# Last stage of a decoder kernel: one loop over all sets of heads instead of two phases for each pair of items

**Profile.** One profiled execution on the slowest core, in us unless ns is written; L12 is line 12 of the kernel. 1 busy time (PEld: TensorE's weight loads), 2 busy tenths in 40 slices (PEclk: granted clock), 3 DMA queues, 4 the chain that ended last, 5 costly groups with the idle time before them and its releaser, 6 DMA issues.

```text
span 1726.7 us, 29693 instructions
## 1 busy us (share of the span) xinstructions
PE 1408.6 (82%) x11984; PEld 1000.1 (58%) x11984; DVE 1260.4 (73%) x2443; ACT 895.2 (52%) x1801; POOL 310.3 (18%) x261
## 2 busy tenths in 40 slices
PE   4486999999877777978955779999997877689696
PEld 2455777777665444544434467777776644454453
DVE  1867899999866768376367779999997576863944
ACT  3453677777635520533563547777775535125144
POOL 0030444143321100000001234343233121000000
PEclk9797999999998967989977979999999888689798
DMA  9800111111000000000000001111110000000000
GB/s 301 246 25 2 52 43 44 32 41 30 23 9 3 7 1 1 1 1 1 1 24 1 1 25 45 40 44 37 34 29 23 1 1 1 1 1 1 1 1 25
DMA packets 79064, 51.82 MB, mean 30 GB/s; under 512 B 5968, under 2 KB 76521, under 8 KB 78672
## 3 DMA queue, kind: packets, MB, share of 16 engines
q1 hardware_dynamic: 74832, 41.82, 8.2%
q0 software_dynamic: 4096, 8.11, 1.7%
HBM read 19.20 MB, written 31.00 MB: 29 GB/s over the span
## 4 chain that ended last, share of the span: by engine, by line
PE 57%; DVE 35%; ACT 4%; issue 2%; DMA 1%; SPq 1%; POOL 0%; DVEq 0%; POOLq 0%
DVE arena L1922 8%; PE PS L804 7%; PE PS L1033 6%; DVE arena L1756 4%; PE PS L1061 4%; PE PS L763 3%; PE PS L747 3%; PE PS L791 3%; DVE xs L1446 2%; DVE stats L1428 2%; PE PS L812 2%; DVE arena L1558 2%; PE PS L1051 2%; PE PS L843 2%; DVE arena L1556 2%
## 5 line engine op out<-in xcount | busy, mean ns | idle before, releaser
L1405 ACT ACTIVATE arena<-PS 128x512 f32<-128x512 f32 x256 | 133.4, 626 | 256.0 <-PE PS L1033 256.0
L1958 DVE SCALAR_TENSOR_TENSOR arena<-PS,r_w,arena 128x128 f32<-128x128 f32 x224 | 63.5, 343 | 159.2 <-PE PS L1061 159.2
L1007 PE MATMUL PS<-arena 32*128 32x256 f32 x1024 | 99.1, 517 | 57.2 <-DVE arena L1922 46.2
L1922 DVE TENSOR_REDUCE arena<-PS 128x8 f32<-128x2048 f32 x64 | 142.3, 2284 | 0.3
L2040 POOL TENSOR_SCALAR arena<-arena 128x512 f32<-128x512 f32 x56 | 83.2, 1485 | 322.7 <-ACT arena L1262 322.7
L804 PE MATMUL PS<-arena 128*128 128x128 f32 (+1 forms) x1024 | 127.9, 278 | 12.8 <-DVE arena L1756 12.8
L804 PEld LDWEIGHTS PS<-arena 128*128 128x128 f32 x1024 | 119.1, 191 | 25.0 <-DVE arena L1756 24.8
L1981 POOL TENSOR_TENSOR arena<-arena,consts 128x512 f32<-128x512 f32 x16 | 24.7, 1542 | 509.2 <-ACT arena L1158 509.2
L1007 PEld LDWEIGHTS PS<-arena 32*128 32x128 f32 x1024 | 61.1, 244 | 93.9 <-DVE arena L1922 77.5
L1033 PE MATMUL PS<-arena 32*128 32x256 f32 x1024 | 102.1, 400 | 15.3 <-ACT arena L1405 8.4
L1756 DVE TENSOR_TENSOR arena<-PS,consts 128x1024 f32<-128x1024 f32 x64 | 78.4, 1224 | 41.8 <-PE PS L791 41.8
(11 more groups left out here) (268 smaller groups left out, 3501.0 us busy)
## 6 DMA issues: line engine op xcount, KB each, us to landing
sent<-zero SPq DMA_DIRECT2D x8, 1024.0 KB, 10.3
made<-zero SPq DMA_DIRECT2D x8, 1024.0 KB, 10.3
made<-arena SPq DMA_DIRECT2D x60, 128.0 KB, 1.8
arena<-sent SPq DMA_DIRECT2D x52, 128.0 KB, 2.1
weights<-w_pack SPq DMA_DIRECT2D x1, 3592.0 KB, 11.4
x_in<-x SPq DMA_DIRECT2D x8, 256.0 KB, 6.1
out<-xs SPq DMA_DIRECT2D x8, 256.0 KB, 2.4
consts<-const_pack SPq DMA_DIRECT2D x1, 1320.0 KB, 13.4
```

Of the source, the lines that this page charges most:

```text
L1007: mm = pe.matmul(bank(j, h)[:, t * T:(t + 1) * T], lhsT=m_Q[j][lanes, q, at:at + P], rhs=m_K[j][lanes, q, b * T:(b + 1) * T], start=True, ...
L1405: act.activation(m_P[j][:, 4 * (n % 2) + h].rearrange("p k t -> p (k t)"), bank(j, h), ACT.Exp, scale=float(SD) ** -0.5).then_inc(*S[f"m_e ...
L1922: v.tensor_reduce(mx.rearrange("p t h -> p h t"), four, AX.X, ALU.max, negate=True).then_inc(*S[f"m_max_read{j}"].up(pn))
```

**Starting point.**

- time, median of 3 runs: 1728.72 us (1728.33 to 1731.74)
- the profiled execution, its own time: 1728.5 us
- its span: 1726.7 us
- PE busy: 1408.6 us, 82%
- DVE busy: 1260.4 us, 73%
- ACT busy: 895.2 us, 52%
- POOL busy: 310.3 us, 18%
- mean granted TensorE clock: 0.9 of full speed

**Reference program.**

```python
q, k, v = split(x @ W_qkv + b_qkv)               # 16 heads of 8
a = softmax(q @ k.T / sqrt(8)) @ v               # per batch row, 256 x 256 per head
w = softmax over the 2 best of (x @ W_gate + b_gate)
m = sum over e of w[e] * (x @ W_experts[e] + b_experts[e])
out = layernorm(x + a + m)                       # as the kernel adds it up
```

**Patch.** The pairs are gone. After an opening that handles queries, keys, gates and the maxima of the first four sets of item 0, one loop runs over the 32 sets of a round. Step g issues on TensorE the scores of set g+1, the first half (two heads) of the maxima product of set g+4, the product with the values of set g, one 512-column expert product (half of a tile's eight experts), the second half of the maxima product, and then, in even steps, the four transposes of a quad's maxima, in odd steps (from item 1 on) the four transposes that bring one tile of the previous item's heads back to tokens. Banks 0 to 3 hold scores, bank 4 the product with the values, bank 5 in turn the expert product, the transposed maxima, the tile of heads and the values of the next item, and banks 6 and 7 the half product of the maxima. VectorE follows with two 128 x 1024 reductions, four expert sums, and in turn the masked addition of the maxima or the division of a tile. The masks of queries and keys are both made by ScalarE now. The maxima go into the old input tile instead of a zeroed one, and a mask is applied when they are added. GpSimd clears the spare columns of the values and adds the two expert sums. The gates of all four items are ranked in one go. The diff, cut to its core (the removed lines are in the listing above; a semaphore's `.at(now, n)` waits for its n-th rise of the round):

```diff
# PSUM banks and the tile of the maxima
+        spare_bank = PS[:, 5, :]
+        def maxima_of(quad):
+            return xs[:, quad % 2]
+        def max_banks(s):
+            return PS[:, 4:6, :] if s < 2 * AHEAD and s % 2 else PS[:, 6:8, :]
...
# TensorE
+            def heads_step(now, g):
+                i, n, m = g // SETS, g % SETS, g + AHEAD
+                if g + 1 < ALL_SETS:
+                    scores(now, g + 1)
+                if m < ALL_SETS:
+                    max_scores(now, 2 * m)
+                attend(now, g)
+                moe_step(now, g)
+                if m < ALL_SETS:
+                    max_scores(now, 2 * m + 1)
+                if n % 2 == 0 and g // 2 + 1 < ALL_QUADS:
+                    pe.wait_ge(*S["m_moe_sum"].at(now, 4 * (g + 1)))
+                    rows_of_maxima(now, g // 2 + 1)
+                if n % 2 and i:
+                    pe.wait_ge(*S["m_moe_sum"].at(now, 4 * (g + 1)))
+                    pe.wait_ge(*S["m_quad_kept"].at(now, QUADS * i))
+                    tokens_first(i - 1, n // 2, spare_bank).then_inc(*S["m_heads"].up(now))
+                if n == 5 and i + 1 < ITEMS:
+                    if i:
+                        pe.wait_ge(*S["m_attention"].at(now, TILES * (i - 1) + n // 2 + 1))
+                    else:
+                        pe.wait_ge(*S["m_moe_sum"].at(now, 4 * (g + 1)))
+                    values(now, i + 1, spare_bank)
+            def max_scores(now, s):
+                m, two = s // 2, (2 * (s % 2), 2 * (s % 2) + 1)
+                i, q, b = m // SETS, m % SETS // IB, m % IB
+                j = i % 2
+                pe.wait_ge(*S["m_QK"].at(now, QUADS * i + q + 1))
+                if s >= 2 * AHEAD:
+                    pe.wait_ge(*S["m_max_read"].at(now, s))
+                elif s >= 2:
+                    pe.wait_ge(*S["m_max_read"].at(now, s - 1))
...
+                    for h in two:
...
+                        mm = pe.matmul(max_banks(s)[:, h % 2, t * T:(t + 1) * T], lhsT=m_Q[j][lanes, q, at:at + P],
...
+                mm.then_inc(*S["m_max_scores"].up(now))
+            def rows_of_maxima(now, quad):
+                pe.wait_ge(*S["m_max_read"].at(now, 2 * AHEAD if quad == 0 else 4 * (quad + 1)))
+                for t in tiles:
+                    mm = pe.transpose(spare_bank[:, t * P:(t + 1) * P], maxima_of(quad)[:, t], ident)
+                mm.then_inc(*S["m_mxT"].up(now))
+            def scores(now, g):
+                i, q, b = g // SETS, g % SETS // IB, g % IB
+                j = i % 2
+                pe.wait_ge(*S["m_q_less"].at(now, QUADS * i + q + 1))
...
+                    if g > 0:
+                        pe.wait_ge(*S["m_exp"].at(now, 4 * (g - 1) + two[1] + 1))
...
+                            mm = pe.matmul(PS[:, h, k * T:(k + 1) * T], lhsT=m_K[j][lanes, q, at:at + P],
...
+                    mm.then_inc(*S["m_scores"].up(now, 2))
+            def attend(now, g):
+                i, q, b = g // SETS, g % SETS // IB, g % IB
+                j = i % 2
+                if g % SETS == 0:
+                    pe.wait_ge(*S["m_v_kept"].at(now, i + 1))
+                if b == 0 and g:
+                    pe.wait_ge(*S["m_quad_kept"].at(now, g // IB))
+                pe.wait_ge(*S["m_exp"].at(now, 4 * (g + 1)))
...
+                        mm = pe.matmul(PS[lanes, 4, b * T:(b + 1) * T], lhsT=m_V[j][:, HALF * b + k, 4 * q + h],
+                                       rhs=m_P[j][:, 4 * (g % 2) + h, k], start=(k == 0), stop=(k == HALF - 1))
+                mm.then_inc(*S["m_pv"].up(now))
+            def moe_step(now, g):
+                i, n = g // SETS, g % SETS
+                t, half = n // 2, n % 2
+                if g:
+                    pe.wait_ge(*S["m_moe_sum"].at(now, 4 * g))
+                if n % 2 and (g - 1) // 2 + 1 < ALL_QUADS:
+                    pe.wait_ge(*S["m_q_less"].at(now, (g - 1) // 2 + 2))
+                elif n == 6 and i + 1 < ITEMS:
+                    pe.wait_ge(*S["m_v_kept"].at(now, i + 2))
+                elif n and n % 2 == 0 and i:
+                    pe.wait_ge(*S["m_attention"].at(now, TILES * (i - 1) + n // 2))
+                elif n == 0 and i > 1:
+                    pe.wait_ge(*S["m_attention"].at(now, TILES * (i - 1)))
+                pe.matmul(spare_bank, lhsT=m_xT[i][:, t * P:(t + 1) * P], rhs=W("m_we", half * BANK, BANK),
+                          start=True, stop=True).then_inc(*S["m_moe"].up(now))
+            def tokens_first(i, t, dst):
+                for q in range(QUADS):
+                    mm = pe.transpose(dst[:, q * P:(q + 1) * P], m_oT[i % 2][:, q, t * P:(t + 1) * P], ident)
+                return mm
...
# ScalarE
+            def quad_of(now, it, q):
+                j = it % 2
+                act.wait_ge(*S["q_kept"].at(now, ITEMS + it + 1))
+                act.wait_ge(*S["m_k_kept"].at(now, it + 1))
+                act.activation(m_Q[j][:, q], m_q[it], ACT.Identity, scale=col(f"quad{q}"))
+                act.activation(m_K[j][:, q], m_k[it], ACT.Identity, scale=col(f"quad{q}"), bias=col(f"spare{q}")
+                               ).then_inc(*S["m_QK"].up(now))
+            def keep_values_of(now, it, src):
+                act.wait_ge(*S["m_v_made"].at(now, it + 1))
+                act.wait_ge(*S["m_V_cleared"].at(now, it % 2 + 1))
+                for t in tiles:
+                    e = act.activation(m_V[it % 2][:, t, :, 0:SD],
+                                       src[:, t * P:(t + 1) * P].rearrange("p (h d) -> p h d", d=SD), ACT.Copy)
+                e.then_inc(*S["m_v_kept"].up(now))
+            def keep_quad(now, quad):
+                i, q = quad // QUADS, quad % QUADS
+                act.wait_ge(*S["m_pv"].at(now, (quad + 1) * IB))
+                if i > 1 and q == 0:
+                    act.wait_ge(*S["m_attention"].at(now, TILES * (i - 1)))
+                act.activation(m_oT[i % 2][:, q], PS[:, 4, :], ACT.Copy).then_inc(*S["m_quad_kept"].up(now))
+            def exp_of(now, g, h):
+                i = g // SETS
+                if h % 2 == 0:
+                    act.wait_ge(*S["m_scores"].at(now, 4 * g + h + 2))
+                if g >= 2 and h == 0:
+                    act.wait_ge(*S["m_pv"].at(now, g - 1))
+                act.activation(m_P[i % 2][:, 4 * (g % 2) + h].rearrange("p k t -> p (k t)"), PS[:, h, :], ACT.Exp,
+                               scale=float(SD) ** -0.5).then_inc(*S["m_exp"].up(now))
...
+                keep_in(now, 0)
+                keep_in(now, 1)
+                keep_queries(now, 0, 1)
+                quad_of(now, 0, 0)
+                keep_in(now, 2)
+                keep_in(now, 3)
+                quad_of(now, 0, 1)
+                keep_queries(now, 1, 1)
+                quad_of(now, 0, 2)
+                keep_queries(now, 2, 3)
+                quad_of(now, 0, 3)
+                keep_queries(now, 3, 2)
+                gate_exp(now, 1, 0, 0, ITEMS)
+                keep_values_of(now, 0, PS[:, 1, :])
+                act.wait_ge(*S["turned"].at(now, ITEMS + 1))
+                for it in items:
+                    e = act.activation(m_cT[it], PS[0:TILES * EXPERTS, 0, it * P:(it + 1) * P], ACT.Copy)
+                e.then_inc(*S["m_wT_kept"].up(now))
+                for q in range(QUADS):
+                    quad_of(now, 1, q)
+                for g in range(ALL_SETS):
+                    i, n = g // SETS, g % SETS
+                    exp_of(now, g, 0)
+                    exp_of(now, g, 1)
+                    if g and n % 2 == 0:
+                        keep_quad(now, g // 2 - 1)
+                    exp_of(now, g, 2)
+                    exp_of(now, g, 3)
+                    if n == 6 and i + 1 < ITEMS:
+                        keep_values_of(now, i + 1, spare_bank)
+                    if n % 2 and i + 2 < ITEMS:
+                        quad_of(now, i + 2, n // 2)
+                keep_quad(now, ALL_QUADS - 1)
...
# VectorE
+            def maxima(now, s):
+                m = s // 2
+                i, q, b = m // SETS, m % SETS // IB, m % IB
+                v.wait_ge(*S["m_max_scores"].at(now, s + 1))
+                if s % 4 == 0 and s < 8:
+                    v.wait_ge(*S["x_biased"].at(now, 2 * ITEMS + s // 4 + 1))
+                mx = maxima_of(m // IB)[:, HALF * b:HALF * (b + 1)].rearrange("p t (h l) -> p t h l", l=LANES)
+                mx = mx[:, :, 2 * (s % 2):2 * (s % 2) + 2, SD * ((q + 1) % QUADS)]
+                v.tensor_reduce(mx.rearrange("p t h -> p h t"), max_banks(s).rearrange("p h (t k) -> p h t k", k=T),
+                                AX.X, ALU.max, negate=True).then_inc(*S["m_max_read"].up(now))
+            def less_maxima(now, quad):
+                i, q = quad // QUADS, quad % QUADS
+                v.wait_ge(*S["m_mxT"].at(now, quad + 1))
+                v.scalar_tensor_tensor(m_Q[i % 2][:, q], in0=spare_bank, scalar=col(f"spare{q}"), in1=m_Q[i % 2][:, q],
```

(172 more changed lines are left out.)

216 lines of the change are left out of this document (29 added, 187 removed), and 3 rows, old and new, of the table RISES.

**Outcome.** Run time stayed within half a per cent, up by 0.44%.

The changed kernel took 1739.84 us (median of 13 runs, 1731.84 to 1741.61), the kernel before 1731.0 us (1724.15 to 1733.56): a ratio of 1.0044, 95% interval 1.003 to 1.0058. The change made the kernel slower by 0.4%. The profiled execution took 1731.84 us with a span of 1729.9. Ten of the 13 runs lie between 1738 and 1742 us at a mean granted clock of 0.908 or 0.909, three, the profiled one among them, at 1732 to 1733 us and 0.913 or 0.914, so the trace shows only 3.2 of the 8.8 us, and what follows reads from it where time is spent, not the last 5 us.

What follows compares the result with a forecast made beforehand. TensorE was taken to bound the loop: 182 us, with opening 33 and end 8, makes 223 us a round instead of 262. Two rounds save 78, less 8 for clock: 1658 us, range 1625 to 1698.

Steps and rivals of the forecast that it cites:

- a step of 5.7 us: Merged loop: 4.9 us of TensorE work, 0.6 of wait, and the last items' extra waits make 5.7 us a step.
- a loop of 182 us: The 32 merged steps of a round take 182 us, where the pairs took 221.5.
- What bounds each phase before: Kernel before, last stage: VectorE bounds the maxima, busy 35.54 us; TensorE bounds the sets, busy 62.23 of 69.60 us.
- maxima products, of the same shape and number, 1.16: TensorE's work in a loop step: the maxima product costs the same 1.16 us as the scores.
- The wait inside a step: Loop step: TensorE waits 0.6 us for VectorE, as expert product and transposes of maxima and heads share one bank.
- The clock's 8 us: Whole kernel: 8 us of the 78 us gain given back for a lower clock in places.
- the strongest way to the slower side: Loop waits hold the clock at 0.77: a step takes 7.1 us, rounds gain nothing, 1735 us; slower overall 0.04.
- The opening: Start of a round: 36 us becomes 33, losing key masks (3.64 us) and tile clearing, adding eight half reductions (9 us).
- The end: End of a round: 8 us, with one item's variance instead of four.

**Why the prediction was wrong.**

The prediction was 1658 us, with a 94% chance of faster, from a step of 5.7 us (4.9 us of TensorE's work, 0.6 of waiting, the rest for the last items) and a loop of 182 us in place of 221.5, with 8 us for a lower clock. The kernel got slower by 0.4%, 1739.8 us. Two causes were found, and the larger is the order on the shared bank. In every even step the next scores wait for the expert sums, a reduction and the masked addition of the maxima, 2.97 us of VectorE in series, and this waiting goes along with a lower granted clock, 0.93 and 0.92 in the two loops. With the transposed maxima and their addition moved ahead in the step, and nothing left out, the kernel took 1699.4 us, 40 less, with its loops at a clock of 0.98. The second is the maxima product at twice its price. Cut into halves of two heads, each half takes 0.96 us, as long as the scores of all four heads (0.97 us), since a wave of two matmuls of 32 partitions lasts 216 ns just as a wave of four. With half of it left out (the maxima of half the rows stale) the kernel took 1714.9 us, 25 less. With both edits it took 1678.2, inside the range of the forecast, 1625 to 1698.

Point by point:

- What bounds each phase before was read rightly: VectorE in the maxima, TensorE in the sets. That the maxima product cost nothing there, hidden behind VectorE's 2.22 us reduction, holds too: with half of it left out that kernel took 1731.6 us against 1729.5.
- The term "maxima products, of the same shape and number, 1.16" failed. Same shape and number of matmuls is not the same time. Two halves were 2 x 0.96 us at full clock, so TensorE's work of a step is 5.73 us and not 4.9. I took the issue rate of the four-head form from the trace and used it for a two-head form; the diff's `for h in two` with two banks said that only half of the array would be in use. Only one half lies on the path: with the work back at 4.87 us the step fell by 0.45 us, from 6.48 to 6.03.
- The wait inside a step, put at 0.6 us, failed as well. TensorE idled 0.75 us a step in the changed kernel, which looks near, but only because the second half product fills what would be waiting: with TensorE's work at the forecast's 4.9 us (half of the product left out) it idled 1.16 us, nearly twice the 0.6. The wait was put down as a constant, too, and not as something that the order of the step sets.
- The clock's 8 us failed. It was named as the strongest way to the slower side, at 0.77 and 1735 us; the total came near that by luck, the loops' clock being 0.93 and 0.92, above the 0.91 and 0.90 of the same stretches before. But the low clock lay elsewhere. Before, it was low in the maxima (0.76 to 0.79), which VectorE bounds: with TensorE at 0.54 that phase took the same 35.60 us as at 0.78. The sets, which TensorE bounds, ran at 0.95 to 1.00. In the loop TensorE is on the path in every step, and the steps at a lower clock took 21 us more in two rounds than the same steps at full clock. What an edit brings depends on this: leaving half of the product out lowered the first loop's clock to 0.88 and gave back part of the gain; moving the wait away raised it to 0.98, and of the 37 us between the two traces' loops only 10 are shorter steps at full clock.
- Per two sets the loop takes 12.95 us where the two phases took 11.72 (7.28 and 4.44). 28 of the 32 steps are of this kind: 14 x 1.2 is 17 us lost in a round, by estimate. With the 9 to 12 us of the clock this eats what dropping the phases' ends and refills gave, and the loop came out at 221.1 us against 221.5.
- The opening was put at 33 us and took 36.2, as before (36). The terms named for it do not add up to 33: 36 less 3.64 for the masks plus 9 for the reductions is 41, less a clearing without a number. Why it took 36.2 was not tried. The end, put at 8 us, took 5.3 (864.3 to 869.6).
- 20 us stay open between the 1678.2 us with both causes taken away and the forecast 1658. Two steps took 11.7 us there, 5.84 each against 5.7, which is 8 us of it in 56 steps.

The Trainium skill ("TensorE: Matmul & The Clock Gate", Part 3) gives 3.07 times for four row tiles at once over one, measured with 512 columns. The trace agrees in direction: four in a wave of 216 ns against two in the same 216 ns; no run here compares four with one.

**What to carry to other kernels.**

Before a product is cut into halves to fit fewer banks, look at which groups of partitions each half uses: matmuls of 32 partitions come in waves, and a wave half full costs as much as a full one. A phase that is bounded by one engine hides the others' work for free; merging two phases puts that work on the path, so its price has to be counted anew as it will be issued, not as it was. And when several users take turns on one bank, order them so that what the next step needs comes first: with the same instructions that was worth 40 us here, more than half of it by way of the clock, going by the steps of the traces. Ask of a low clock whether TensorE is on the path where it is low: under VectorE's reductions it cost nothing, in the loop 21 us. A swap that frees one wait, but delays the release of another single buffer, was worth almost nothing per step.

**What the runs showed of the hardware that was not expected.**

A half product and the scores behind it ran together when nothing stood between them: the matmuls of heads 2 and 3 of one and of heads 0 and 1 of the other started 20 to 30 ns apart. It saved no wave, since the scores' heads 2 and 3 then went alone. Nor did they start in the order of the program: the eight matmuls of the half product stand before those of the scores, and yet, in the kernel with the transposed maxima moved ahead, the first of the scores started at 719.97 us, before the third of the half product at 720.26. The scores alone show the same: written as heads 0 and 1 for both tiles of keys, then heads 2 and 3, they started with all four heads at once (724.41 to 724.45). With transposes of 128 partitions between them half product and scores did not run together; those took 0.6 us for themselves. And TensorE work that was left out did not always come back as time: with half of the maxima product gone the maxima's phase of the kernel before ran at a granted clock of 0.54 instead of 0.78 and took the same 35.60 us.
